# A graph attention layer: weight product formed first, and the 0/1 adjacency tile held stationary in the main product

**Profile.** The page is one execution under the profiler, slowest core; times in us unless marked ns, Lnnn a source line. Parts: engine busy times, 40 slices in busy tenths (PEclk is TensorE's granted clock), DMA queues, the critical chain, the costliest instruction groups (busy, mean ns, idle before and its releaser), DMA issues.

```text
span 1130.5 us, 16702 instructions
## 1 busy us (share of the span) xinstructions
PE 1030.0 (91%) x4912; PEld 525.6 (46%) x5003; DVE 856.8 (76%) x1922; ACT 858.3 (76%) x1610; POOL 236.7 (21%) x265
## 2 busy tenths in 40 slices
PE   1933969999999999999999999999999999999991
PEld 1733834444444444444444444445454444444541
DVE  3999889866586858586867676777868686868576
ACT  2942968767878787878787878787878878787873
POOL 0177004222121211212121212030302121210000
PEclk9975989999999999999999999999999999999996
DMA  7950009999799998979696969798999999999011
GB/s 162 219 89 1 1 14 203 219 206 179 123 163 164 156 179 137 197 118 216 103 217 102 216 105 212 121 197 137 181 150 168 150 167 151 166 154 163 1 38 40
DMA packets 157403, 160.58 MB, mean 142 GB/s; under 512 B 5170, under 2 KB 153264, under 8 KB 157360
## 3 DMA queue, kind: packets, MB, share of 16 engines
q0 software_dynamic: 135168, 134.23, 72.8%
q1 hardware_dynamic: 22192, 25.82, 8.9%
HBM read 285.86 MB, written 8.39 MB: 260 GB/s over the span
## 4 chain that ended last, share of the span: by engine, by line
PE 83%; DVE 10%; ACT 2%; issue 2%; SPq 1%; DMA 1%; DVEq 0%; ACTq 0%
PE acc L533 75%; PE hp L557 5%; PE acc L503 2%; DVE junk_v L691 2%; DVE c L644 2%; DVE gbuf L838 2%; DMA xz<-in_x 1%; ACT gbuf L342 1%; DVE gbuf L831 1%; DVE st L639 1%; ACT junk_a L349 1%; DVE mT L724 1%; SPq L256 0%; SPq L253 0%; DVE xz L685 0%
## 5 line engine op out<-in xcount | busy, mean ns | idle before, releaser
L533 PE MATMUL acc<-ms,gbuf 128*128 128x512 bf16 x4005 | 885.9, 380 | 11.4 <-ACT ms L397 4.6
L397 ACT ACTIVATE ms<-mT,s 128x512 bf16<-128x512 bf16 x1024 | 639.3, 708 | 110.0 <-PE acc L533 94.3
L533 PEld LDWEIGHTS acc<-ms,gbuf 128*128 128x128 f16 x4096 | 400.6, 98 | 487.2 <-issue 5.3
L303 POOL DMA_DIRECT2D xz<-in_adj x128 | 86.0, 678 | 514.6 <-DVE mT L724 443.2
L724 DVE STREAM_TRANSPOSE mT<-raw 128x2048 uint32<-128x2048 uint32 x64 | 146.4, 2303 | 55.8 <-ACT ms L397 52.2
L303 POOL DMA_DIRECT2D raw<-in_adj x128 | 108.1, 853 | 261.7 <-DVE mT L724 219.8
L724 DVE STREAM_TRANSPOSE mT<-xz 128x2048 uint32<-128x2048 uint32 x64 | 147.9, 2311 | 13.0 <-ACT ms L397 6.3
L503 PE MATMUL acc<-wg,gbuf 128*128 128x256 f32 x256 | 68.9, 417 | 36.0 <-ACT gbuf L355 17.8
L410 ACT ACTIVATE xz<-xz 128x256 f32<-128x256 f32 x64 | 24.5, 408 | 74.1 <-DVE xz L880 72.3
L719 DVE TENSOR_SCALAR xz<-xz 128x8192 bf16<-128x8192 bf16 x32 | 72.8, 2275 | 0.0
L503 PEld LDWEIGHTS acc<-wg,gbuf 128*128 128x128 f32 x256 | 50.1, 206 | 47.4 <-ACT gbuf L355 23.0
(11 more groups left out here) (131 smaller groups left out, 624.4 us busy)
## 6 DMA issues: line engine op xcount, KB each, us to landing
raw<-in_adj POOLq DMA_DIRECT2D x128, 512.0 KB, 11.1
xz<-in_adj POOLq DMA_DIRECT2D x128, 512.0 KB, 8.9
xz<-in_x SPq DMA_DIRECT2D x32, 256.0 KB, 11.9
xz<-in_x SPq DMA_DIRECT2D x16, 512.0 KB, 8.4
out_rows<-xz SPq DMA_DIRECT2D x16, 512.0 KB, 9.4
wa<-in_L_gnn_W_att SPq DMA_DIRECT2D x1, 128.0 KB
gbuf<-in_L_gnn_a_att SPq DMA_DIRECT2D x1, 128.0 KB
wg<-in_L_gnn_W_gcn SPq DMA_DIRECT2D x1, 127.5 KB
```

The lines of the kernel that those rows point to most:

```text
L303: pool.dma_start(dst, adj_v[ib, a, :, :, q * QN:(q + 1) * QN]).then_inc(adj_loaded[q], 16)
L397: act.activation(ms[:, (u % 2) * UT + j, :], src, ACT.Copy, scale=beta[:, u * UT + j:u * UT + j + 1]).then_inc(scaled, 1)
L533: i = pe.matmul(acc[b][h][:, :], g[:, t, part, h * P:(h + 1) * P], ms[:, t % SLOTS, :], start=(t == 0 and part == 0), stop=(t == TILES - 1 ...
```

**Old kernel.**

| | before |
|---|---|
| median time | 1129.65 us |
| the profiled execution's span | 1130.5 us |
| PE busy | 1030.0 us (91%) |
| DVE busy | 856.8 us (76%) |
| ACT busy | 858.3 us (76%) |
| POOL busy | 236.7 us (21%) |
| chain that ended last: PE / DVE / ACT | 83% / 10% / 2% |
| main matmuls, L533 | 75% of the chain |
| product with `W_att`, L557 | 60.6 us busy, 5% of the chain |
| node matmuls, L503 | 68.9 us busy, 2% of the chain |
| POOL's comparison of the adjacency, L311 | 2 of 20.9 us |
| DVE's comparison, L719 | 62 of about 2.28 us |
| granted TensorE clock, 28 to 60 us / 60 to 100 us / 500 to 617 us | 1.00 / 0.69 / 1.00 |
| DVE and ACT busy in the 116.8 us from 500 us | 87.2 us and 94.9 us |

**Reference program.**

```python
h = jnp.maximum(_layernorm(x, axis=-1), 0.0)
logx = logmap0(h, c)
Wx = logx[:, 1:] @ W_gcn                                # 8192x255 @ 255x255
h_in = logmap0(proj(expmap0([0 | Wx], c), c), c)        # a scale per row of Wx
h = h_in @ W_att                                        # 8192x256 @ 256x256
e = h @ a_att[:256] + (h @ a_att[256:]).T
att = softmax(where(adj > 0, e, -9e15), axis=1)
h_prime = att @ h                                       # the large product
emb = proj(elu(h_prime), c)
out = x + expmap0(sigmoid(logmap0(emb, c)), c)
```

**Change tried.**

`W_gcn @ W_att` is formed once, with the attention column as its first column, and lies beside `W_gcn` in `wg`; each node tile is multiplied by both at once (511 columns instead of 256), the first 255 serving only the norm. The main product then gives finished sums by rows: a 128 x 128 slice of `ms` is stationary, and the high and low halves of `g` move, 512 columns. The product with `W_att` after each block, its copies and its PSUM buffers go; eight accumulators use all PSUM banks, and `normalise` adds the two halves. POOL no longer compares; DVE does it for all quarters. The two square sums of the node stage change engines, the weights are loaded by ACT's queue, and the mean row moves to the end of block 0.

```diff
-        wg = sb("wg", [P, DH, D], F32)
-        wa = sb("wa", [P, DH, D + 1], F32)
+        wg = sb("wg", [P, DH, 2 * D - 1], F32)
-        acc = [[pb(f"acc{b}{h}", [P, IB]) for h in range(DH)] for b in range(2)]
-        hp = [pb(f"hp{i}", [P, 512]) for i in range(RT)]
+        acc = [[pb(f"acc{b}{k}", [P, 2 * D]) for k in range(RT)] for b in range(2)]
+        zp = [acc[0][2:4], acc[1][0:2]]
...
# POOL
             for q in range(NRAW):
                 load_adj(0, q)
-            for q in range(NRAW):
-                pool.wait_ge(adj_loaded[q], 16 * QUAD)
-                pool.tensor_scalar(raw[q], raw[q], 0.0, None, ALU.is_gt).then_inc(is_set, 1)
...
# ACT, node stage
-            def h_square(n, k):
-                ...
+            def z_square(n):
+                for t in (2 * n, 2 * n + 1):
+                    act.wait_ge(z_copied, t + 1)
+                    after(act, z_squared, t)
+                    act.activation(junk_a[:, 0:D - 1], zp[n % 2][t % 2][:, 0:D - 1], ACT.Square,
+                                   accum_out=n2[:, t:t + 1]).then_inc(z_squared, 1)
             def node_chunk(c, last=False):
                 for k in range(CP):
                     n = c * CP + k
+                    hT_copy(n, k)
                     ...
                         h_tiles(n + 1, k + 1)
-                    h_square(n, k)
+                    if n > 0:
+                        z_square(n - 1)
                     ...
-                    hT_copy(n, k)
+            act.dma_start(a2b[:, :], ...)
+            act.wait_ge(consts_set, 4)
+            act.dma_start(wa[:, 0, 0:D], w_att[1:P + 1, :]).then_inc(weights_loaded, 16)
...
# PE
+            def turn_weights():
+                pe.wait_ge(weights_loaded, 16 * 5)
+                ... 4 transposes of wg into pm
+            def join_weights():
+                pe.wait_ge(prep_ready, 1)
+                for h in range(DH):
+                    for m in range(DH):
+                        i = pe.matmul(pm2[:, h * D:(h + 1) * D], wgT[:, m, h * P:(h + 1) * P], wa[:, m, :],
+                                      start=(m == 0), stop=(m == DH - 1))
...
             def mult(n, k):
                 pe.wait_ge(hT_copied, n + 1)
-                after(pe, z_copied, n - 1)
+                after(pe, z_copied, 2 * (n - 1))
+                after(pe, z_squared, 2 * (n - 1))
                 for e in range(2):
                     for h in range(DH):
-                        i = pe.matmul(zp[k % 2][:, e * D:(e + 1) * D], hT[k % 2][:, h, e, :], wg[:, h, :],
+                        i = pe.matmul(zp[k % 2][e][:, 0:2 * D - 1], hT[k % 2][:, h, e, :], wg[:, h, :],
                                       start=(h == 0), stop=(h == DH - 1))
...
                     pe.wait_ge(scaled, ib * TILES + (t + 1))
-                    for h in range(DH):
-                        for part in range(2):
-                            i = pe.matmul(acc[b][h][:, :], g[:, t, part, h * P:(h + 1) * P], ms[:, t % SLOTS, :],
-                                          start=(t == 0 and part == 0), stop=(t == TILES - 1 and part == 1))
+                    for k in range(RT):
+                        i = pe.matmul(acc[b][k][:, :], ms[:, t % SLOTS, k * P:(k + 1) * P],
+                                      g[:, t, :, :].rearrange("p s d -> p (s d)"),
+                                      start=(t == 0), stop=(t == TILES - 1))
                     i.then_inc(multiplied, 1)
...
-            def project(j, ks, serial=False):
-                ...
-                    for h in range(DH):
-                        i = pe.matmul(hp[k][:, 0:D + 1], uT[:, h, k * P:(k + 1) * P], wa[:, h, :],
-                                      start=(h == 0), stop=(h == DH - 1))
...
                     if u == 0 and not (isinstance(ib, int) and ib < 2):
-                        pe.wait_ge(acc_copied, (ib - 1) * DH)
+                        pe.wait_ge(acc_read, (ib - 1) * RT)
...
# DVE
             def z_copy(n, k):
+                for e in range(2):
+                    dve.wait_ge(z_multiplied, 2 * n + e + 1)
+                    dve.tensor_scalar(xz_t[:, 2 * n + e, :], zp[k % 2][e][:, D - 1:2 * D - 1],
+                                      1.0, None, ALU.mult).then_inc(z_copied, 1)
-            def z_square(t):
+            def h_square(t):
+                ... the same operation, on hb
...
             def turn_unit(ib, u):
                 if u % 2 == 0:
-                    if not (isinstance(ib, int) and ib == 0 and q < NRAW):
-                        dve.wait_ge(adj_loaded[q], (ib + 1) * (16 * QUAD))
-                        dve.tensor_scalar(raw[q], raw[q], 0.0, None, ALU.is_gt).then_inc(is_set, 1)
+                    dve.wait_ge(adj_loaded[q], (ib + 1) * (16 * QUAD))
+                    dve.tensor_scalar(raw[q], raw[q], 0.0, None, ALU.is_gt).then_inc(is_set, 1)
...
-            def copy_acc(j, b, serial=False, halved=False):
-                ...
             def normalise(j, b, ks, serial=False):
                 ...
+                    halves = acc[b][k][:, :].rearrange("p (s d) -> p d s", s=2)[:, 0:1, :]
+                    own.go(dve.tensor_reduce(den[:, i:i + 1], halves, AX.X, ALU.add))
                 ...
+                    dve.tensor_tensor(hrow[:, k, :], acc[b][k][:, 0:D], hrow[:, k, :], ALU.add)
```

More of the change, by code:

```diff
@@ L109, in row_buffer @@
             return xz[:, rest + i * RT * D:rest + (i + 1) * RT * D]
-        uT = row_buffer(0).rearrange("p (h i) -> p h i", h=DH)
-        hrow, *erow = [row_buffer(i).rearrange("p (k d) -> p k d", d=D) for i in (1, 2, 3)]
-        xt = [row_buffer(i).rearrange("p (k d) -> p k d", d=D) for i in (4, 5)]
+        hrow, *erow = [row_buffer(i).rearrange("p (k d) -> p k d", d=D) for i in (0, 1, 2)]
+        xt = [row_buffer(i).rearrange("p (k d) -> p k d", d=D) for i in (3, 4)]
         gbuf = sb("gbuf", [P, TILES * 2 * D], F16)
@@ L146, in gnn_kernel @@
         diag_top = wide[:, 12:14, :].rearrange("p a b -> p (a b)")
-        acc = [[pb(f"acc{b}{h}", [P, IB]) for h in range(DH)] for b in range(2)]
-        hp = [pb(f"hp{i}", [P, 512]) for i in range(RT)]
-        pm, pm2 = hp[3], hp[2]
-        hTp = [acc[0][i] for i in range(2)]
-        zp = [acc[1][i] for i in range(2)]
+        acc = [[pb(f"acc{b}{k}", [P, 2 * D]) for k in range(RT)] for b in range(2)]
+        pm, pm2 = acc[1][2], acc[1][3]
+        hTp = acc[0][0:2]
+        zp = [acc[0][2:4], acc[1][0:2]]
+        wide_turn, wide_top = acc[1][0:2]
         consts_set = sem("consts_set")
@@ L247, in load_x @@
                                  x_nodes[a, :, bass.ts(c, CP), :]).then_inc(x_loaded[c], 16)
[L249 to L257, removed]
+            for c in range(CHUNKS):
                 load_x(c)
@@ L338, in h_tiles @@
                 after(act, h_transposed, n - 1)
-                after(act, a_step, 2 * (n - 1))
+                after(act, h_squared, 2 * (n - 1))
                 for e in range(2):
@@ L343, in h_tiles @@
                                    bias=nbias[:, t:t + 1], scale=rstd[:, t:t + 1]).then_inc(h_ready, 1)
-            def h_square(n, k):
-                act.wait_ge(h_ready, 2 * n + 2)
+            def z_square(n):
                 for t in (2 * n, 2 * n + 1):
-                    after(act, a_step, t)
-                    act.activation(junk_a[:, 0:D - 1], hb[k % 2][:, t % 2, 1:D], ACT.Square,
-                                   accum_out=ny2[:, t:t + 1]).then_inc(a_step, 1)
+                    act.wait_ge(z_copied, t + 1)
+                    after(act, z_squared, t)
+                    act.activation(junk_a[:, 0:D - 1], zp[n % 2][t % 2][:, 0:D - 1], ACT.Square,
+                                   accum_out=n2[:, t:t + 1]).then_inc(z_squared, 1)
             def hT_copy(n, k):
                 act.wait_ge(h_transposed, n + 1)
-                after(act, z_multiplied, n - 1)
+                after(act, z_multiplied, 2 * (n - 1))
                 act.activation(hT[k % 2], hTp[k % 2][:, :].rearrange("p (h e j) -> p h e j", h=DH, e=2),
@@ L481, in _ @@
             pe.wait_ge(consts_set, 4)
-            pe.wait_ge(prep_ready, 1)
-            for h in range(DH):
-                pe.matmul(pm[:, h * P:(h + 1) * P], ones[:, :], diag[:, h, :], start=True, stop=True)\
-                  .then_inc(prep_multiplied, 1)
+            def turn_weights():
+                pe.wait_ge(weights_loaded, 16 * 5)
+                for m in range(DH):
+                    for h in range(DH):
+                        i = pe.transpose(pm[:, m * D + h * P:m * D + (h + 1) * P], wg[:, h, m * P:(m + 1) * P],
+                                         ident[:, :])
+                i.then_inc(prep_multiplied, 1)
+            def join_weights():
+                pe.wait_ge(prep_ready, 1)
+                for h in range(DH):
+                    for m in range(DH):
+                        i = pe.matmul(pm2[:, h * D:(h + 1) * D], wgT[:, m, h * P:(h + 1) * P], wa[:, m, :],
```

(147 more changed lines are left out.)

58 lines of the change are left out of this document (25 added, 33 removed).

**Outcome.** Run time went up by 2.3%.

The changed kernel takes 1157.33 us (median of four, 1155.7 to 1158.51), the one before 1130.15 us on the same chip: a ratio of 1.0233, 95% interval 1.0217 to 1.0248. The forecast was 1090 us. The profiled execution has a span of 1154.0 us.

The account below looks back on a forecast made before the run. PE was taken to bound both stages touched, though the node stage not throughout. Node stage +14, block 0 +2, product with W_att -52 and tail -4 summed to -40 us, giving 1090 us, range 1078 to 1106.

Parts of the forecast that it names:

- the start of the node stage: Node stage: its first product taken at 27 us, its end before the change at 144 us; no term for a shift.
- an earlier arrival of the weights: Start of the kernel: if the weights come earlier, the time may end lower than 1090 us; no size given.
- The wider node product: Node stage: 511 columns cost 1.7 us more per pair, 54 us over 32 pairs; stage about 131 us, 14 us longer.
- The other way that the forecast thought the strongest: Node stage: PE, waiting between pairs, falls to the lower clock; pair some 8 us, time about 1215 us; slower given 0.05.
- The stall of POOL's comparison: Node stage: POOL's comparison holds DVE, two such; with the comparison on DVE, at 2.3 us each, 40 us of stall goes.
- Block 0: First block of the main stage: comparing on DVE there adds some 2 us.
- the tail: After the last block: loses its copy and the first part of its product, by estimate 4 us less.
- the price of the product: Main stage: the product with W_att goes, 3.47 us of PE's own time in 15 blocks, so 52 us leave the path.

**Why the prediction was wrong.**

**The main cause, which the forecast did not have: the weights come 41 us late.** The sum took the start of the node stage as given, at 27 us. The change moved the five weight loads from SP's queue, where they stood between the first and the second chunk of `x`, to ACT's queue, with all eight chunks issued by SP at once. The weights landed at 63.3 us instead of 22, and since they must be turned and joined before the first node product, that started at 70.17 us instead of 27.12. With nothing but the loads put back to SP, behind the first chunk of `x`, the changed kernel took 1116.6 us instead of 1157.3: 40.7 us, and the kernel is then faster than before, by 1.2%. The kernel before, given the late loads alone, took 1162.6 us instead of 1130.4. The forecast named an earlier arrival of the weights, as a way to end lower, and not a later one; yet the diff showed the move, and the profile before showed the DMA engines at 218 GB/s from 28 to 60 us, about the most that any stretch of it shows.

The queue itself is not slow. With the loads left on ACT and `x` held after its first chunk until the weights were there, they landed at 19.7 us and the kernel took 1113.0 us. The weights wait for other transfers: SP's 8.4 MB of `x`, and from 40 us the adjacency that POOL loads. The packets in the changed kernel's trace show the weights' queue moving only some 19 KB in each 4 us from 12 to 60 us, beside the bulk of `x` until 44 us and beside the adjacency after it, but for one stretch (143 KB from 48 to 52 us); how the delay divides between the two was not tried. The Trainium skill, "DMA: Bandwidth & Descriptors", section "Issuing engines are not separate DMA queues", says that transfers started by several engines run on the same 16 DMA engines and interleave, so that issuing from another engine saves sequencer time alone. The trace agrees on the sharing: the weights landed at 63.3 us beside `x` and at 19.7 us with `x` held. The section adds that this time is usually small relative to the transfer; here it was not: two issues held ACT's queue for 13.2 and 28.1 us, the second of them out of 46.5 us from its issue to its landing, and ACT's first square root, which before began at 11.0 us, came at 46.3 us.

**The wider node product: right in sum, in part by luck.** The forecast had 131 us from the first to the last product, 14 us more than before: 1.7 us more for each of 32 pairs, less a stall of 40 us. It took 131.6 us, 14.7 more. Within it two sizes offset each other: a pair steps by 3.87 us, not 4.1, but PE waits for ACT at the joints of the chunks, 6.9 us in all. The other way that the forecast thought the strongest, a node stage at the lower clock, did not come about: the granted clock was 1.00, 2.4 GHz, from 60 to 205 us.

**The stall of POOL's comparison: right in kind, smaller in size.** The forecast took 40 us of stall out of the node stage and put 2 us on block 0 for the comparison on DVE. With that comparison given to DVE in the kernel before, and nothing else, the time fell by 31.4 us to 1099.0 us, and the node products by 36.5 us, not 40, since a pair without the stall takes 2.5 us rather than 2.4. In the kernel before a DVE instruction on 8 columns stood for 19.08 us beside POOL's 20.87 us. The Trainium skill, "SBUF — State Buffer", section "Who interferes with whom", states that a DVE instruction with two SBUF inputs contends with a GpSimd instruction that reads SBUF, that the port pair they share is an exclusive lock, and that issue order decides who blocks; the two DVE instructions that stood, an addition and a square with both inputs in SBUF, started 0.1 us behind POOL's and agree with it, though they ended 1.4 and 1.7 us before POOL's as recorded.

**Block 0: 8.2 us longer, not 2.** DVE's two extra comparisons cost about what was forecast: 2.3 us in block 0 when made alone in the kernel before. What was missed is the mean row (the mean over all nodes, for rows without a neighbour), moved to the end of block 0. DVE, which works in order, waited there 9.0 us for PE's last node sums with the first unit of block 1 still to compare and transpose, and PE then waited 5.2 us for ACT's scaled tile. PE then started block 1 at the lower clock: granted 0.52 from 289.4 to 294.0 us. With that unit put ahead of the mean row, the wait and the slow start went, and the kernel with early weights fell from 1116.6 to 1108.4 us: 5.3 us in block 0 and 2.2 us behind it.

**The main stage and the tail: the price of the product right, 11 us too much in all.** The forecast had 52 us for the product with `W_att` over 15 blocks and 4 us for the tail. The price was right: a block took 58.7 us before and 55.25 us where block 1 does not start slowly (788.24 us for 3652 matmuls, with early weights and the mean row put later), 3.48 us less where the forecast had 3.47. The 2.2 us that the stage gave too little, 49.9 and not 52, are the slow start after the mean row. The rest is the tail, 5.1 us longer and not 4 shorter. In the changed kernel the chain leaves PE at 1079.1 us, 42 us before the last matmul ends, and goes through ACT and DVE, which still finish the rows of block 14. DVE starts its last units there 10.65, 10.66 and 7.01 us apart before and 11.80, 10.64 and 7.00 us after, where PE needs 6.9 us for a unit, and from the transposition of the last block's fifth unit to the end the span is 70.4 us before and 72.4 us after. So PE's saving there is not collected: the rows of the last block are first normalised 7.6 us after the last matmul instead of 3.6, and from there to the end takes 25.2 us instead of 24.1. This is read from the two traces; it was not tried.

**From the node stage to the main stage: 2.2 us more, not forecast.** ACT, which now squares the last product, loads its next function table 1.0 us after that product ends, where before it did so 2.3 us ahead of its end; PE's first wait there, for DVE, grew from 4.4 to 7.0 us. This too is read from the traces alone.

In sum, of the 63.5 us between the forecast of -40 and the span's +23.5, the start is 43, the tail 9, block 0 6, the slow start after it 2, the way from the node stage to the main stage 2, and the node stage 1.

One comparison the forecast did not draw: by its own sum nearly all of the 40 us came from taking the comparison off POOL, as the wider node product (54 us) and the product with `W_att` and the tail (56 us) about cancel. The kernel before with that one step took 1099.0 us, less than every form of the changed kernel that was run, of which the best, with early weights and the mean row put later, took 1108.4 us. So the rest of the change, as built here, cost more than it gave; which of its parts did was not tried singly.

**What to carry to other kernels.**

When a change moves a load to another queue or behind other loads, put its landing into the sum as a term: a small transfer that a chain waits for can take the time of the large ones in flight. Here 0.65 MB landed 41 us later, and ACT, whose queue issued it, could not start computing until 45.0 us. Issue first what the first product needs, and let the bulk wait. Where a step goes in order on an engine, look at what it leaves standing behind it: the mean row was some 1 us of DVE's work, and its place cost 7.5 us, 2.2 of them through the lower clock after PE's wait. And where a change has several parts, price each part alone: here one of them, run alone, beat the whole.

**What the runs showed of the hardware.**

- A load's issue can hold a computing engine. ACT's two issues took 13.2 and 28.1 us beside 8.4 MB of `x` on SP's queue and 5.0 and 5.4 us with `x` held back, and ACT's first work, a table load, waited for them until 45.0 us.
- The five weight loads landed at 22 us between chunks of `x` on one queue, at 63.3 us from a second queue beside them, and at 19.7 us from that second queue alone.
- A matmul with 128 columns of 0/1 weights times values stationary and 512 f16 columns moving runs at the pace of the other way about: 215.8 ns each in the chain at a granted clock of 1.00 (788.24 us for 3652), and before 117.46 us for two blocks less two products of 3.47 us, 215.9 ns each, beside weight loads of 98 ns each in both.
